# Keeping one dense tile in four of a layer's second product in memory, and loading it in the tail in place of computing it again

## The chip, the cores and the metric

One core of one Trainium2 chip runs the whole program. The metric is the device time of one execution in microseconds; the kernel before has 2760.11 us as the median of three runs.

## The reference

Two graph layers run over x, 100,000 nodes by 64 features, with 25,000 edges sorted by their target. Cut to what matters here:

```python
# L0, three sage layers; each is  mean of neighbours @ Wl.T + x @ Wr.T + b
h  = sage_conv(x, Wl0, Wr0, b0)                 # [100000, 128]
h0 = relu(batchnorm(h, g0, be0));  res = h0
h1 = sage_conv(h0, Wl1, Wr1, b1)                # [100000, 128]
h2 = relu(batchnorm(h1, g1, be1)) + res
x1 = layernorm(x + sage_conv(h2, Wl2, Wr2, b2)) # [100000, 64]
# L1: relational messages over the edges, self weight, bias
out = layernorm(x1 + messages / degree + x1 @ self_weight + bias)
```

The batch norm of layer 1 needs the mean and variance of h1 over all nodes before any h2 can be made. Nodes without an incoming edge ("dense" rows here, all nodes are treated as such first) need only the Wr products; the rows of nodes that are the target of an edge are computed apart and written over the result.

## The kernel before, in words

The 100,000 nodes are cut into 196 dense tiles of 512 nodes (the last has 160). A tile lies transposed in SBUF, features on the 128 partitions and nodes in the free dimension. The 25,000 edges are 49 groups of 512. The program is a row of blocks, each of which runs an own instruction stream on every engine, held together by semaphores; the order on an engine is the order in which its stream is written.

**Layer 1** (663 to 1143 us). One turn of `group(g)` takes one edge group and the four dense tiles d = 4g to 4g+3. For each tile TensorE makes the first product (`first_pair`, two tiles at a time), ScalarE turns it into h0 (`relu_dense`), SyncE stores h0 to `h0_dense`, TensorE multiplies h0 by Wr1 (`second_dense`, L1473) into `pH1`, which is a single PSUM bank, and VectorE takes the tile's statistics from it (`stats_dense`, L1577), after which the bank is free for the next tile (`d_stats`). The product itself is thrown away. Between these, the edge rows of a later group are loaded (`load_rows`, L1376 on SyncE), completed by four gathers of GpSimd (L1439), transposed (L1480), and summed by target (`runs.keep`, L214, on VectorE; `runs.scale`, L219, on ScalarE).

**The tail** (from 1844 us) comes after the batch norm is known. `DenseRows` walks through the same 196 tiles again: h0 and a transposed x are loaded eight tiles ahead (`load_h0`, `load`, L1877 and L1873), both issued by ScalarE; TensorE makes the product with Wr1 again, scaled by the batch norm (`second`, L1894, tile `dH1`); VectorE makes h2 from it in one instruction (`residual`, L1985), as max(product, -shift) + h0; TensorE then multiplies x and h2 by the last weights (`third`, L1905 and L1909). That max form leaves h2 short by the shift of the batch norm, and so the shift's image is added to x (`shift_rows`, L1950, on ScalarE, 256 columns). ScalarE then takes sums of squares for two layer norms (`squares`, L1942, 16 instructions) and their roots (L1975), VectorE scales (L1992, L2000, L2011), and SyncE stores.

One call of `dense.scalar(d)` on ScalarE holds, in this order: the two loads for tile d+7, the squares of tiles d-1 and d-3, a root, and `shift_rows` of tile d+4. The tail's outer loop over steps G calls it once per step in the first 60 steps (the relational messages run beside it, with gathers on GpSimd at L2499 and a layer norm on ScalarE, L2581 and L2576), and three times per step after that (the sums of the second graph layer run beside it). In a three-tile step the first call is followed by the normalising of a message group (L2581), and after the third comes the root at L2576, for which VectorE first has to finish its own three tiles and the aggregate at L2627 and L2630. `tiles(G, ...)` sets which tiles a step has: 60+3k, 61+3k and 62+3k.

## Time and profile before

| what | value |
|---|---|
| median of 3 runs | 2760.11 us (2756.62 to 2760.66) |
| the profiled execution | 2763.92 us, span 2761.9 us |
| TensorE busy | 2371.9 us (86%) |
| VectorE busy | 1854.1 us (67%) |
| ScalarE busy | 1378.4 us (50%) |
| GpSimd busy | 1732.6 us (63%) |
| moved by DMA | 554.88 MB |
| granted clock, mean | 0.963 |

The span is the time from the first to the last instruction that the profiler saw, and the execution's own time is 2.0 us longer. Busy shares are averages over stages that are limited by different things, so the tail and layer 1 have to be read apart. A chain of waits shows which engine's work ended last at each moment; an engine in it is one that a saving would have to touch.

### The profile page before, as it was taken

Reading aid. Unit: us, or ns where it says so; the run is one execution under the profiler, and the core shown is the slowest. Engines: PE = TensorE matmul, PEld = TensorE weight load, DVE = VectorE, ACT = ScalarE, POOL = GpSimd, SP = SyncE. Lnnn points to the kernel's source line nnn. Section 1 sums busy time; section 2 is a strip of 40 time slices with the busy share of each in tenths; the row PEclk is TensorE's granted clock in tenths of the full one; section 3 lists DMA queues with packets and bytes.
Section 4 is the critical chain, followed back from the end, with each engine's and each line's share of the span. In section 5 each row is a group of like instructions: output and inputs, shape, how many; then the busy total and the mean of one; then the engine's idle time right before and its main releaser. Section 6 shows DMA issues by size and latency. Waiting matters only on the chain. (4 is left out here: it accounts for less than half of the span.)

```text
span 2761.9 us, 56006 instructions
## 1 busy us (share of the span) xinstructions
PE 2371.9 (86%) x13955; PEld 1750.8 (63%) x13955; DVE 1854.1 (67%) x6299; ACT 1378.4 (50%) x5453; POOL 1732.6 (63%) x1824
## 2 busy tenths in 40 slices
PE   2798999887999999788969999967777899999995
PEld 1786878784555555433427777755555677777775
DVE  2555656664555555455567888858887788888885
ACT  0111111113555555444434555538888777777773
POOL 0877776763666666477216776657777477777534
PEclk9999999998999999999989999979999999999996
DMA  4675766775888888688756777756666666666651
GB/s 151 188 210 143 209 173 193 203 196 165 277 275 275 275 275 274 206 240 236 211 158 219 233 231 231 223 165 170 176 179 168 171 192 190 186 182 185 187 155 57
DMA packets 544539, 554.88 MB, mean 201 GB/s; under 512 B 173850, under 2 KB 388089, under 8 KB 543379
## 3 DMA queue, kind: packets, MB, share of 16 engines
q1 hardware_dynamic: 345969, 340.35, 39.9%
q10 hardware_dynamic: 143520, 150.69, 17.6%
q0 software_dynamic: 54848, 61.56, 10.2%
q8 instruction: 75, 1.23, 0.2%
q14 instruction: 127, 1.04, 0.1%
HBM read 338.40 MB, written 215.16 MB: 200 GB/s over the span
## 5 line engine op out<-in xcount | busy, mean ns | idle before, releaser
L954 ACT ACTIVATE sums_xT<-sums_pRel,b_pair 128x256 f32<-128x256 f32 x196 | 92.8, 474 | 481.5 <-PE sums_pRel L1018 477.4
L1577 DVE BATCH_NORM_STATS2 statD<-layer_pH 128x512 f32 (+1 forms) x196 | 136.6, 697 | 217.8 <-PE layer_pH L1473 217.8
L2523 POOL DMA_INDIRECT out<-tail_M,out_idx x196 | 197.4, 1007 | 130.3 <-issue 124.8
L2145 POOL DMA_INDIRECT u_by_rel<-layer_ue,rel_pos x196 | 206.9, 1056 | 110.8 <-issue 108.0
L2499 POOL DMA_INDIRECT tail_A<-agg,tail_ue x228 | 219.3, 962 | 91.0 <-issue 73.4
L1439 POOL DMA_INDIRECT layer_Z<-agg,layer_idx x196 | 188.0, 959 | 133.3 <-DMA layer_Z<-x_src 79.0
L937 POOL DMA_INDIRECT sums_Z<-in_x,sums_dst_i x196 | 205.4, 1048 | 82.2 <-issue 62.0
L1909 PEld LDWEIGHTS tail_pU<-U_h,tail_dh 128*128 128x128 f32 x1568 | 240.4, 194 | 21.7
L2511 POOL DMA_INDIRECT tail_M<-msg_by_rel,rel_pos x196 | 192.4, 982 | 89.1 <-issue 55.8
L1909 PE MATMUL tail_pU<-U_h,tail_dh 128*128 128x128 f32 x1568 | 241.4, 277 | 0.0
L1905 PE MATMUL tail_pU<-U_x,tail_xT 128*128 128x256 f32 (+1 forms) x784 | 238.2, 386 | 1.2 <-DVE tail_dh L1985 1.2
L1894 PE MATMUL tail_dH<-tail_dh,tail_Wr1s 128*128 128x512 f32 x392 | 212.0, 624 | 31.3 <-DVE tail_dh L1985 27.9
L925 POOL DMA_INDIRECT sums_xs<-in_x,sums_src_i x196 | 198.2, 1011 | 60.1 <-issue 59.8
L1473 PE MATMUL layer_pH<-layer_h0d,Wr1T 128*128 128x512 f32 x392 | 214.4, 629 | 6.3 <-DVE statD L1577 1.3
L1942 ACT ACTIVATE tail_sq<-tail_pU 128x64 f32<-128x64 f32 (+1 forms) x784 | 162.9, 220 | 86.0 <-issue 80.5
L1905 PEld LDWEIGHTS tail_pU<-U_x,tail_xT 128*128 128x128 f32 (+1 forms) x784 | 135.8, 194 | 96.0 <-issue 90.7
L1942 ACT ACTIVATE tail_sq<-tail_y 128x64 f32<-128x64 f32 (+1 forms) x784 | 191.1, 263 | 0.0
L1664 POOL DMA_INDIRECT A_pre<-agg,slot_idx x148 | 140.0, 946 | 70.4 <-issue 48.6
L2000 DVE SCALAR_TENSOR_TENSOR tail_y<-tail_pU,tail_dr,biasC_row 128x64 f32<-128x64 f32 (+1 forms) x784 | 168.4, 277 | 6.9
L219 ACT ACTIVATE layer_agg_out<-layer_run_kept,weight_col 128x128 f32<-128x128 f32 x196 | 78.7, 402 | 180.9 <-DVE layer_run_kept L214 178.3
L1985 DVE SCALAR_TENSOR_TENSOR tail_dh<-tail_dH,tail_shift,tail_dh 128x512 f32<-128x512 f32 x196 | 145.1, 740 | 32.4 <-PE tail_dH L1894 32.2
L1942 ACT ACTIVATION_READ_ACCUMULATOR tail_sq<-tail_y 128x1 f32 (+1 forms) x784 | 163.2, 208 | 0.0
(374 smaller groups left out, 6519.8 us busy)
## 6 DMA issues: line engine op xcount, KB each, us to landing
h_dense<-layer_h0d SPq DMA_DIRECT2D x195, 256.0 KB
tail_dh<-h_dense ACTq DMA_DIRECT2D x187, 256.0 KB
layer_run_dst_tile<-dst_flat SPq DMA_DIRECT2D x98, 256.0 KB
h_dst<-bn_h SPq DMA_DIRECT2D x98, 256.0 KB
sums_xd<-in_x SPq DMA_DIRECT2D x195, 128.0 KB
xT_dense<-sums_xT ACTq DMA_DIRECT2D x195, 128.0 KB
layer_xT<-xT_dense SPq DMA_DIRECT2D x195, 128.0 KB
out<-tail_o SPq DMA_DIRECT2D x195, 128.0 KB
```

What stands on the lines that cost most here:

```text
L925: eng.indirect_dma_start(xs[:, slot, j, 0:IN], None, x, bass.IndirectOffsetOnAxis(ap=src_i[:, t:t + 1], axis=0))\
L937: eng.indirect_dma_start(Z[:, slot, j, 0:IN], None, x, bass.IndirectOffsetOnAxis(ap=dst_i[:, t:t + 1], axis=0))\
L1439: eng.indirect_dma_start(Z[:, slot, j, IN:P], None, agg0, bass.IndirectOffsetOnAxis(ap=idx[:, slot, j:j + 1], axis=0))\
L1473: eng.matmul(pH1[:, 0:w], Wr1T[:], h0d[:, slot % 4, 0:w], start=True, stop=True).then_inc(d_h1, 1)
L1894: eng.matmul(self.pH1[:, slot % 2, 0:w], self.Wr1s[:], self.h0[:, slot, 0:w], start=True, stop=True)\
L1905: eng.matmul(bank[:, h * 256:(h + 1) * 256], self.xT[:, slot, h * p:(h + 1) * p], U_x[:], start=True, stop=False)
L1909: ins = eng.matmul(bank[:, q * P:(q + 1) * P], self.h2[:, slot % 4, (2 * k + h) * p:(2 * k + h + 1) * p], U_h[:], start=False, stop=k == 1)
L1942: ins = eng.activation(junk[0:p, d % 2, q, :], rows[:, q, :], ACT.Square, accum_out=self.sum[0:p, at_slot, norm, q:q + 1])
L2145: eng.indirect_dma_start(u_by_rel, bass.IndirectOffsetOnAxis(ap=rel_pos[:, t:t + 1], axis=0), ue[:, slot, j, :], None).then_inc(scattered[ ...
L2499: eng.indirect_dma_start(A[:, slot, j, :], None, agg2, bass.IndirectOffsetOnAxis(ap=ue[:, slot, j, OUT:].bitcast(I32), axis=0))\
L2511: eng.indirect_dma_start(M[:, t, :], None, msg_by_rel, bass.IndirectOffsetOnAxis(ap=rel_pos[:, t:t + 1], axis=0))\
L2523: eng.indirect_dma_start(out, bass.IndirectOffsetOnAxis(ap=out_idx[:, t:t + 1], axis=0), M[:, t, :], None, bounds_check=N_NODES - 1, oob_i ...
```

## The change

In layer 1, VectorE copies `pH1` of the first tile of each group of four into a new buffer `h1d` ahead of the statistics, and SyncE stores it (49 stores of 256 KB to `h1_dense`), after the four h0 stores of the group and ahead of the load of the next rows. In the tail, tiles with d % 4 == 0 ("kept") are no longer multiplied by Wr1. Their h1 is loaded by ScalarE as a third load; ScalarE makes the batch norm and relu in one activation of 512 columns, in the place where it shifted x; VectorE adds h0. Since this form has the shift in it, x is not shifted for that tile.

```diff
@@ layer 1, SyncE, group()
                         store_dense(g * J + j, j)
+                    eng.wait_ge(h1d_ready, g + 1)
+                    eng.dma_start(at(h1_dense, g), h1d[:, slot, :]).then_inc(h1d_stored[slot], 16)
@@ layer 1, VectorE
+                def copy_dense(d, slot, turn):
+                    eng.wait_ge(d_h1, d + 1)
+                    eng.wait_ge(h1d_stored[slot], 16 * turn + 16)
+                    eng.tensor_copy(h1d[:, slot, :], pH1[:]).then_inc(h1d_ready, 1)
...
+                        if j == KEPT_H1:
+                            copy_dense(d, slot, turn)
                         stats_dense(d)
@@ tail, class DenseRows
+            def kept(self, d):
+                return d % J == 0
+            def load_h1(self, eng, d, slot):
+                eng.dma_start(self.h1[:, slot // J, :], at(h1_dense, d // J)).then_inc(self.h1_loaded[slot // J], 16)
             def second(self, eng, d, slot, turn):
+                if self.kept(d):
+                    return
             def shift_rows(self, eng, d, slot, turn):
                 eng.wait_ge(self.loaded[slot], 16 * turn + 16)
+                if self.kept(d):
+                    eng.wait_ge(self.h1_loaded[slot // J], 16 * turn + 16)
+                    eng.activation(self.h1[:, slot // J, :], self.h1[:, slot // J, :], ACT.Relu, bias=SH1, scale=SC1)\
+                        .then_inc(self.shifted, 1)
+                    return
             def scalar(self, eng, d, slot):
                         self.load_h0(eng, d - 1 + self.SLOTS, (slot - 1) % self.SLOTS)
+                        if self.kept(d - 1 + self.SLOTS):
+                            self.load_h1(eng, d - 1 + self.SLOTS, (slot - 1) % self.SLOTS)
             def residual(self, eng, d, slot):
+                if self.kept(d):
+                    n = slot % self.SLOTS
+                    eng.wait_ge(self.h0_loaded[n], 16 * (d // self.SLOTS) + 16)
+                    eng.wait_ge(self.shifted, d + 1)
+                    if d >= 4:
+                        eng.wait_ge(self.u_done, d - 3)
+                    eng.tensor_tensor(self.h2[:, slot % 4, :], self.h1[:, n // J, :], self.h0[:, n, :], ALU.add)\
+                        .then_inc(self.h2_ready, 1)
+                    return
-                eng.wait_ge(self.second_done, d + 1)
+                eng.wait_ge(self.second_done, d - d // J)
```

The order of instructions shows where these land. On VectorE in layer 1, one group of the loop reads before (the rows behind the message copy; `run_kept` is the running sum by target, `statD` the statistics):

```order
L1577 BN_STATS statD<-layer1_pH1 128x6
L214 COPY layer1_run_kept<-layer1_run_sums 128x128
L1577 BN_STATS statD<-layer1_pH1 128x6
L193 TENSOR_TENSOR layer1_run_S<-layer1_run_dst_tile,dst_col 128x512
L214 COPY layer1_run_kept<-layer1_run_sums 128x128
```

and now, with all lines of the file some places further down:

```order
L1587 COPY layer1_h1d<-layer1_pH1 128x512
L1592 BN_STATS statD<-layer1_pH1 128x6
L214 COPY layer1_run_kept<-layer1_run_sums 128x128
L1592 BN_STATS statD<-layer1_pH1 128x6
L193 TENSOR_TENSOR layer1_run_S<-layer1_run_dst_tile,dst_col 128x512
```

The copy stands ahead of the first statistics of the group, and so also ahead of the running sum behind them.

On ScalarE in the tail with one tile per step, one step and the start of the next read before (`x1T` and `x1` belong to the messages, `sq1` and `sq2` are the squares):

```order
L1975 ACTIVATE tail_dstd<-tail_dsum,eps_col 128x8
L1950 ACTIVATE tail_xT<-tail_xT,tail_shift 128x256
L2572 ACTIVATE tail_x1T<-tail_pR 128x256
L2581 ACTIVATE tail_x1<-tail_A,tail_std 128x64 x4
L2576 ACTIVATE tail_std<-tail_mv 128x4
L1873 DMA tail_xT<-xT_dense 128x256
L1877 DMA tail_dh0<-h0_dense 128x512
L1942 ACTIVATE tail_sq1,tail_dsum<-tail_pU 128x64 x4
```

and now, in a step whose tile has d % 4 == 0, with the start of the next:

```order
L2012 ACTIVATE tail_dstd<-tail_dsum,eps_col 128x8
L1981 ACTIVATE tail_dh1<-tail_dh1,bn 128x512
L2619 ACTIVATE tail_x1T<-tail_pR 128x256
L2628 ACTIVATE tail_x1<-tail_A,tail_std 128x64 x4
L2623 ACTIVATE tail_std<-tail_mv 128x4
L1892 DMA tail_xT<-xT_dense 128x256
L1896 DMA tail_dh0<-h0_dense 128x512
L1903 DMA tail_dh1<-h1_dense 128x512
L1972 ACTIVATE tail_sq1,tail_dsum<-tail_pU 128x64 x4
```

The activation of 512 columns took the place of the shift of 256, and a third load stands between the root and the squares of the next step. On the other three steps of four one or both of these are absent.

## Rows read from the trace of the kernel before

**Rows 1.** Busy time per stage (columns: window, length, each engine's busy us with its instructions, granted clock, DMA share, GB/s).
```profile
663.00:1143.00 480.00, 472.20 (x2037) 257.37 (x2036) 261.24 (x535) 276.50 (x486) 299.79 (x346) 1.00 0.83 269
1875.00:2139.00 264.00, 188.03 (x1207) 145.07 (x1208) 212.45 (x1004) 220.43 (x1217) 195.83 (x204) 0.98 0.65 176
2190.00:2680.00 490.00, 461.21 (x2861) 381.39 (x2860) 411.21 (x1628) 371.52 (x2401) 339.55 (x343) 1.00 0.63 185
```

**Rows 2.** Chain that ended last, tail with one tile per step (columns: start us, length us, what).
```profile
1959.95 1.88 ACT tail_sq L1942 x16
...
1962.12 0.49 ACT tail_xT L1950
...
1964.20 0.20 ACT tail_std L2576
...
1964.58 0.47 ACTq L1877
...
1965.10 1.88 ACT tail_sq L1942 x16
```

**Rows 3.** Chain that ended last, tail with three tiles per step, one step.
```profile
2465.76 1.88 ACT tail_sq L1942 x16
...
2468.72 1.03 ACT tail_M L2581 x4
...
2469.75 1.76 ACT tail_sq L1942 x16
...
2472.51 1.88 ACT tail_sq L1942 x16
...
2476.76 0.20 ACT tail_std L2576
...
2477.14 0.47 ACTq L1877
...
2477.65 1.88 ACT tail_sq L1942 x16
```

**Rows 4.** Timeline of layer 1, VectorE and TensorE's weight loads (start us, length, instruction, idle before it).
```profile
898.78 0.70 DVE L1577 BATCH_NORM_STATS2 statD<-layer_pH 128x512 f32 x1 [0.87 <-PE layer_pH L1473]
...
899.59 0.30 PEld L1473 LDWEIGHTS layer_pH<-layer_h0d,Wr1T 128*128 128x128 f32 x2 [0.32 <-issue]
...
900.87 0.70 DVE L1577 BATCH_NORM_STATS2 statD<-layer_pH 128x512 f32 x1 [1.20 <-PE layer_pH L1473]
...
901.48 0.27 DVE L214 COPY layer_run_kept<-layer_run_sums 128x128 f32<-128x128 f32 x1
...
902.15 0.30 PEld L1473 LDWEIGHTS layer_pH<-layer_h0d,Wr1T 128*128 128x128 f32 x2 [0.76 <-issue]
```

**Rows 5.** Timeline of layer 1: last gather of a group, and the transposes of its rows.
```profile
903.47 0.95 POOL L1439 DMA_INDIRECT layer_Z<-agg,layer_idx  x1 [0.31 <-issue]
...
908.72 0.60 PE L1480 MATMUL layer_pZT<-ident,layer_Z 128*128 128x128 f32 x4
```

**Rows 6.** Chain that ended last, end of the one-tile steps.
```profile
2142.37 11.81 DMA tail_A<-agg,tail_ue
```

**Rows 7.** Groups by line, whole span (line, engine, op, names, shapes, count | busy us, mean ns | idle before).
```profile
L1581 DVE COPY layer_msg<-layer_pM 128x512 f32<-128x512 f32 x49 | 33.3, 679 | 10.6 <-PE layer_pM L1492 10.6
...
L2254 ACT ACTIVATE layer_h2t<-layer_h1t,bn 128x512 f32<-128x512 f32 x49 | 39.4, 803 | 0.0
...
L2317 DVE TENSOR_TENSOR layer_h2t<-layer_h2t,layer_h0t 128x512 f32<-128x512 f32 x49 | 33.6, 685 | 1.4 <-ACT layer_h2t L2254 1.4
...
L1985 DVE SCALAR_TENSOR_TENSOR tail_dh<-tail_dH,tail_shift,tail_dh 128x512 f32<-128x512 f32 x196 | 145.1, 740 | 32.4 <-PE tail_dH L1894 32.2
```

**Rows 8.** Groups by line, three-tile steps (2190 to 2680 us).
```profile
L1894 PE MATMUL tail_dH<-tail_dh,tail_Wr1s 128*128 128x512 f32 x246 | 132.3, 619 | 28.8 <-DVE tail_dh L1985 27.9 <-issue 0.3
```

**Rows 9.** Waits, three-tile steps (waiter, what it waited for: us in total, times, longest).
```profile
DVE tail_run_R L262 <- DMA tail_run_dst_tile<-dst_flat: 32.2, 34, 2.3
...
PE tail_dH L1894 <- DVE tail_dh L1985: 27.9, 43, 1.6
```

More of the change, by code:

```diff
@@ L400, in gnn_program @@
     h0_dense = scratch("h0_dense", [D_GROUPS + 1, P, GROUP])
+    h1_dense = scratch("h1_dense", [E_GROUPS, P, GROUP])
     xT_dense = scratch("xT_dense", [D_GROUPS + 1, P, GROUP // 2])
@@ L1348, in gnn_program @@
             h0d = sb("h0d", [P, 4, GROUP])
+            h1d = sb("h1d", [P, 2, GROUP])
+            h1d_ready, h1d_stored = sem("h1d_ready"), ring("h1d_stored")
             Z = sb("Z", [P, 2, J, P])
@@ L1366, in gnn_program @@
             LAST = E_GROUPS - 1
+            KEPT_H1 = 0
             assert E_GROUPS * J == D_GROUPS + 1
@@ L1424, in _ @@
                 for slot in range(2):
+                    eng.wait_ge(h1d_stored[slot], 16 * len(range(slot, E_GROUPS, 2)) + 16)
                     eng.wait_ge(h0_stored[slot], 16 * len(range(slot, E_GROUPS, 2)) + 16)
@@ L1572, in _ @@
                 runs.start_vector(eng)
+                for i in range(2):
+                    eng.sem_inc(h1d_stored[i], 16)
+                def copy_dense(d, slot, turn):
+                    eng.wait_ge(d_h1, d + 1)
+                    eng.wait_ge(h1d_stored[slot], 16 * turn + 16)
+                    eng.tensor_copy(h1d[:, slot, :], pH1[:]).then_inc(h1d_ready, 1)
                 def stats_dense(d):
@@ L1839, in __init__ @@
                 self.h0 = sb("dh0", [P, self.SLOTS, GROUP])
+                self.h1 = sb("dh1", [P, self.SLOTS // J, GROUP])
+                self.h1_loaded = ring("d_h1_loaded", self.SLOTS // J)
                 self.h2 = sb("dh2", [P, 4, GROUP])
@@ L1882, in start_sync @@
                     self.load(eng, d, d)
+                    if self.kept(d):
+                        self.load_h1(eng, d, d)
             def store(self, eng, d, slot):
@@ L1983, in residual @@
                 w = 4 * self.rows_of(d)
-                eng.wait_ge(self.second_done, d + 1)
+                if self.kept(d):
+                    n = slot % self.SLOTS
[7 more added lines that the diff above has]
+                eng.wait_ge(self.second_done, d - d // J)
                 eng.scalar_tensor_tensor(self.h2[:, slot % 4, 0:w], self.pH1[:, slot % 2, 0:w], self.shift[:, 2:3],
```

## The prediction

> **What bounds the kernel now.** I read the busy times by stage first, then the chain of waits in each stage that the change touches, and only then single instructions. Three stretches matter. In layer 1 TensorE is busy for 472 of 480 us [rows 1]: whatever makes it wait there costs its full length. In the tail with one tile per step TensorE has only 188 of 264 us. In the tail with three tiles per step it has 461 of 490 us (94%), and one would take it for the bound and expect that products left out are time won. The chain of waits says otherwise, and this is the reading on which the forecast rests.
>
> With one tile per step the chain stays on ScalarE, from squares to squares in 1965.10 - 1959.95 = 5.15 us [rows 2]: 16 square instructions (1.88), root, shift of x (0.49), message copy and norm, the root of the message norm (0.20), then the two loads that ScalarE issues itself, then squares again. The loads are in the chain because the sequencer that issues them can dispatch no squares meanwhile: L1877 runs from 1964.58 and the squares start at 1965.10.
>
> With three tiles per step the chain is ScalarE's too, 2477.65 - 2465.76 = 11.89 us per step [rows 3], with one piece on VectorE (the aggregate for which the root at 2476.76 waits). TensorE isn't in it. It is almost full, but it is what waits: 27.9 us of idle time in L1894 ended by VectorE's residual [rows 9]. A second chain of nearly the same length runs beside it, VectorE's work plus the load of the target row: VectorE waited 34 times, 32.2 us, for that load [rows 9].
>
> **The change, part by part.**
>
> *Layer 1, the copy.* VectorE copies 128x512 from PSUM; the same form takes 679 ns [rows 7]. A long VectorE instruction makes room for the next some 0.09 us before its end (statistics at 900.87 last 0.70, the running sum starts 0.61 later [rows 4]), so the statistics of tile 4g come 0.59 us later. VectorE has time (261 of 480 us), but `pH1` is one bank, and TensorE may start tile 4g+1 only after them. How much slack is there? The statistics end at 901.57 and TensorE's load starts at 902.15: 0.58 us. Of these a release itself takes some: statistics that end at 899.48 release a load at 899.59, 0.11 us [rows 4]. Slack 0.47, so 0.59 - 0.47 = 0.12 us per group. Taken over 49 groups 6 us. In every second group of the unrolled loop the copy needs no address arithmetic ahead of it and may start up to 0.1 us earlier; I take **5 us**, with bounds of 2 and 15 (the copy and the statistics not overlapping at all, 0.68 - 0.47 = 0.21, and a wait of its own of 0.11 ahead of the copy: 0.32 per group).
>
> *Layer 1, the store.* SyncE issues a 256 KB store ahead of the load of the next rows, on whose landing GpSimd's four gathers wait. DMA engines are busy 83% of the time at 269 GB/s here [rows 1], so 256 KB take about 0.8 us of a full machine. On top, the running sum behind the copy comes 0.6 us later, and ScalarE's scaling, its relus and the stores that follow them slide by part of that. So the gathers come about 1.2 us later. The last gather is issued until 904.42 and TensorE turns its rows at 908.72 [rows 5], a margin of 4.3 us that has to hold the transfer too. No row shows how long that transfer takes here; the nearest one, in the tail, shows 11.8 us for a gather in a long line [rows 6]. Bounds: 0 (all fits) and 1.2 us per group without any cover, 58 us. TensorE never waited for these rows before, so I take a value near the lower end, a stall of some 0.5 us in a group out of five: **5 us**. Running low on cover is the weakest part of my sum.
>
> *Tail, one tile per step.* A kept tile costs ScalarE two things. The third load: L1877's 0.47 plus the gap to what follows, 1965.10 - 1964.58 = 0.51 us [rows 2], all of it in the chain. And the relu of 512 columns: 803 ns in the same form, SBUF to SBUF with scale and bias from pointers [rows 7], in place of 0.49 for the shift [rows 2]: 0.31 us, in the chain. Together 0.82 us per four tiles. Between tiles 1 and 57 there are 15 of each, 12.3 us. At the end of this part ScalarE waits for gathers that land late [rows 6], and such waits shrink when ScalarE is later: **9.5 us**, bounds 7 and 13. The Trainium skill (ScalarE: Activation LUTs, Step-by-step: what each stage is for) has one element per cycle, 0.833 ns, whatever the function. By that the 256 more columns would be 0.21 us instead of 0.31, and this term 11 us instead of 12.3 before the deduction; the rows decide.
>
> *Tail, three tiles per step.* The three calls of a step differ. Ahead of the second one the loads lie under the message norm: ScalarE executes 1.03 us of L2581 after its last load was issued [rows 3], so a third load is hidden. Ahead of the first and third they are exposed: squares start 0.51 us after L1877 is issued (2477.14 to 2477.65). The relu is the reverse: after the first call it delays the message norm by 0.31; after the second it runs beside the load issues, after the third beside the wait for VectorE's aggregate. Kept tiles fall on the three calls in turn (3 and 4 have no common divisor). Loads: 32, of which two thirds exposed, 21 x 0.51 = 10.9 us. Relus: 33, one third exposed, 11 x 0.31 = 3.4 us. Sum 14.3. Where the second chain (the load of the target row) was the later of the two, its waits take up a part: **11.5 us**, bounds 5 and 16.
>
> *TensorE.* Every kept tile drops two matmuls of L1894; 246 of them take 132.3 us, so 1.08 us a tile at most, for part of it lies beside the neighbours' matmuls [rows 8]. I cost it at nothing, since the work that covers it is ScalarE's 11.89 us. *VectorE's residual*: an add of two SBUF tiles, 685 ns, for 740 [rows 7], 0.05 us less, not in ScalarE's part of the chain. Its new waits (the activation four calls earlier, `third` four tiles earlier) are long over. The two further loads that SyncE issues at the tail's start precede nothing that is waited for first. The other transfers: 12.8 MB more each way in 555.
>
> Sum: 5 + 5 + 9.5 + 11.5 = 31 us. Against the profiled execution (span 2761.9, own time 2763.92) that is 2795; its own time is 0.14% above the median, so for the median 2760.11 + 31 = 2791. I say 2790.
>
> **The rivals.**
>
> *TensorE was the bound in the three-tile steps after all* (faster). For it: 94% busy, by far the fullest engine, and the target-row chain holds VectorE rather than ScalarE in some steps. Against it: it is in no piece of the chain in [rows 3] and waits for VectorE. If it held, 34 kept tiles x 1.08 = 37 us come off at most, layer 1 and the one-tile steps still cost 19.5, and the time is 2760 + 19.5 - 37 = 2743. It decides once less than about half of TensorE's saved microsecond per tile meets a wait of TensorE's own.
>
> *ScalarE's additions are mostly absorbed.* For it: two chains of almost equal length, so part of each addition meets a wait that exists anyway; the message norm covers more than I think. Then the tail gives some 8 us in all, layer 1 5: 2773.
>
> *Layer 1 turns into a transfer bound.* For it: 83% busy DMA before 10% more bytes, and a queue in which the rows' load stands last. Against it: no wait of TensorE for rows so far. If each group stalls for 0.6 us, 29 us instead of 5: 2815. The Trainium skill (DMA: Bandwidth & Descriptors, Queues, rings and completion order) says that each DMA engine serves the queue rows that have work in turn, packet by packet; by that the gathers of GpSimd lose a share whenever SyncE's or ScalarE's row has more to send, in the tail as well, where the 11.8 us of [rows 6] would grow. Nothing in the sum uses that sentence.
>
> **How the numbers follow.** The forecast (2775 to 2803 by its bounds): 0.68. Absorbed, 2764 to 2775: 0.12. Transfer bound, above 2803: 0.12. TensorE bound, under 2755: 0.05. All cancel, within 0.2% (5.5 us, about what a measurement of this kernel can tell from no change): 0.03. For eight in ten I take 2768 to 2808. Slower by over 0.2% 0.91, within 0.2% 0.04, faster 0.05.
>
> **What would show it.** In layer 1: L1473's weight loads waiting for the statistics in 49 places by about 0.12 us, the stage longer by 5 us or, if the store hurts, TensorE's transposes L1480 waiting for gathers. One-tile steps: the interval of squares 5.15 in two steps of four, about 5.46 in one and 5.66 in another. Three-tile steps: TensorE's busy time down by some 30 us with its idle time up by more, and 12.2 us per step. I am wrong if the three-tile steps get shorter, if the third load costs the chain nothing, or if layer 1 grows by more than 20 us.

## The result

The changed kernel takes 2790.98 us (median of 4 runs, 2785.74 to 2794.44), the kernel before on the same chip 2758.36 us (4 runs, 2751.96 to 2760.66). The ratio is 1.012, 95% interval 1.009 to 1.015: slower by 1.2%, 33 us. The forecast was 2790 us, 31 us over the kernel before. The profiled execution of the changed kernel took 2793.89 us, its span 2792.2 us.

The busy times of the profile page, after:

```profile
PE 2360.4 (85%) x13857; PEld 1749.2 (63%) x13857; DVE 1878.5 (67%) x6348; ACT 1386.9 (50%) x5453; POOL 1739.5 (62%) x1824
```

TensorE has 98 matmuls less and is busy 11.5 us less; VectorE, with its 49 copies, is busy 24.4 us more. The span is 30.3 us longer than the 2761.9 of before. The same three stages as in [rows 1], after (window, length, each engine's busy us with its instructions, granted clock, DMA share, GB/s):

```profile
663.00:1148.00 485.00, 473.90 (x2038) 257.76 (x2036) 289.70 (x584) 271.92 (x486) 302.87 (x345) 1.00 0.90 292
1878.00:2154.00 276.00, 200.37 (x1205) 156.44 (x1204) 212.74 (x1016) 224.12 (x1220) 199.82 (x204) 0.91 0.66 181
2208.00:2711.00 503.00, 438.87 (x2791) 370.91 (x2790) 410.78 (x1631) 380.96 (x2403) 340.35 (x340) 1.00 0.67 196
```

Layer 1 needs 485 us where it needed 480, with TensorE still full. In the steps with three tiles TensorE was busy for 461 of 490 us and now is for 439 of 503: its work went down and the stretch got longer. The waits of that last stretch, after (waiter, what it waited for: us in total, times, longest):

```profile
PE tail_dH L1924 <- DVE tail_dh L2032: 34.7, 29, 2.4
DVE tail_run_R L262 <- DMA tail_run_dst_tile<-dst_flat: 20.1, 27, 2.0
```

Beside [rows 9], TensorE waits more for VectorE's residual (34.7 us) although there are fewer products, and 19.2 us more for the new one, L2028. VectorE waits 12 us less for the target row, which looks like the part that the forecast wanted the second chain to take up. It isn't shown, for the kernel layer1_alone (below), whose tail is unchanged, waits as little: between roots 69 and 186 the kernel before has 30.9 us of this wait, layer1_alone 16.9 and the changed kernel 18.4.

**Where it went.** I compare lengths of stages, from one event to another, because the start of layer 1 lay between 654 and 667 us in the profiled executions of this study, before anything that the change touches. "Layer 1" is first to last statistics; the tail is measured from the start of one of ScalarE's roots L2012 (L1975 before) to that of another; there is one per tile, and they are counted from 1.

| | before | after | |
|---|---|---|---|
| layer 1 | 476.8 | 481.2 | +4.4 |
| root 1 to root 54 (one tile per step) | 277.5 | 289.0 | +11.5 |
| root 54 to root 69 | 62.5 | 66.3 | +3.8 |
| root 69 to root 186 (three tiles per step) | 470.3 | 482.5 | +12.2 |

*Layer 1.* VectorE and TensorE's weight loads, after (start us, length, instruction, idle before it):

```profile
903.54 0.69 DVE L1587 COPY layer_h1d<-layer_pH 128x512 f32<-128x512 f32 x1 [1.19 <-PE layer_pH L1480]
904.15 0.69 DVE L1592 BATCH_NORM_STATS2 statD<-layer_pH 128x512 f32 x1
...
904.96 0.30 PEld L1480 LDWEIGHTS layer_pH<-layer_h0d,Wr1T 128*128 128x128 f32 x2 [0.88 <-issue]
```

The copy delays the statistics by 0.61 us, they end at 904.84, and TensorE's next load follows 0.12 us behind their end, where it was 0.58 us before: the slack of [rows 4] is used up, as worked out. The period of a group was 9.81 us; it is now 9.83 and 9.93 in turn (medians), since the loop is unrolled twice and has two bodies. That is 3.4 us over 48 groups. The remaining 1 us are groups in which TensorE waited for gathered rows, which it never did in the trace of before:

```profile
PEld layer_pZT L1487 <- DMA layer_Z<-agg,layer_idx: 3.4, 7, 1.1
PE layer_pZT L1487 <- DMA layer_Z<-agg,layer_idx: 1.8, 3, 0.9
```

*One tile per step.* The chain that ended last, around a kept tile, after (start us, length, what):

```profile
1940.85 1.88 ACT tail_sq L1972 x16
...
1946.02 1.88 ACT tail_sq L1972 x16
...
1948.19 0.79 ACT tail_dh L1981
...
1950.67 0.47 ACTq L1896
...
1951.17 0.46 ACTq L1903
...
1951.67 1.88 ACT tail_sq L1972 x16
```

From 1940.85 to 1946.02 are 5.17 us, as before. The step with the relu and the third load takes 5.65. The third load is there with its full price (squares 0.50 us after L1903 is issued). But relu and load together should have made 0.82, and make 0.48. Both stand in one interval of squares here, since call d ends with the relu of tile d + 4 and the next call begins with the third load of tile d + 8. So the relu costs nothing in this interval, and the experiment no_third_load shows why (below). The prediction had put the two into two different steps, of 5.46 and 5.66 us; that was a misreading of the order.

The granted clock of this stretch fell from 0.98 to 0.91: TensorE was at the lower of its two levels (0.5, 1.2 GHz) for 51 of the 271 us from root 4 to root 54, against 10 of 261. Where that happens the chain runs over TensorE, here in the same stretch further on:

```profile
2017.31 1.11 PE tail_dH L1924 x2
2018.42 0.85 PE tail_pU L1935 x2
2019.27 0.85 PE tail_pU L1939 x4
...
2021.63 0.34 ACTq L1892
```

Two products on `tail_pU` take 0.85 us in this piece (L1935); at the full clock, in another kernel below, they take 0.43 (L1905 there).

*Three tiles per step.* One step of the chain, after, with a third load at the head of the third call:

```profile
2491.07 1.88 ACT tail_sq L1972 x16
...
2495.06 1.76 ACT tail_sq L1972 x16
...
2497.35 0.49 ACT tail_dh L1981
...
2497.87 0.45 ACTq L1903
...
2498.37 1.88 ACT tail_sq L1972 x16
...
2503.55 1.88 ACT tail_sq L1972 x16
```

The step takes 12.48 us instead of 11.89 [rows 3]: L1903 delays the squares by 0.50 us. Between roots 69 and 186 TensorE was busy for 441.9 us before and for 420.7 after; its idle time grew by more, from 28 to 62 us.

### The profile page after: what moved, and what is told of

It is laid out like the page before. It is cut to its first block and busy times, and to the rows that moved or that the text cites. A ratio compares the mean times of both kernels' runs of the same rounds, so it can differ in the third digit from the quotient of the medians.

```text
span 2792.2 us, 56102 instructions
## 1 busy us (share of the span) xinstructions
PE 2360.4 (85%) x13857; PEld 1749.2 (63%) x13857; DVE 1878.5 (67%) x6348; ACT 1386.9 (50%) x5453; POOL 1739.5 (62%) x1824
## 5 line engine op out<-in xcount | busy, mean ns | idle before, releaser
L1446 POOL DMA_INDIRECT layer_Z<-agg,layer_idx x196 | 195.3, 997 | 136.6 <-DMA layer_Z<-x_src 83.1
L1939 PEld LDWEIGHTS tail_pU<-U_h,tail_dh 128*128 128x128 f32 x1568 | 250.9, 201 | 24.7
L1935 PE MATMUL tail_pU<-U_x,tail_xT 128*128 128x256 f32 (+1 forms) x784 | 250.7, 403 | 11.5 <-DVE tail_dh L2032 11.2
L1939 PE MATMUL tail_pU<-U_h,tail_dh 128*128 128x128 f32 x1568 | 250.1, 284 | 0.0
L1924 PE MATMUL tail_dH<-tail_dh,tail_Wr1s 128*128 128x512 f32 x294 | 165.2, 645 | 61.4 <-DVE tail_dh L2032 36.4
L1935 PEld LDWEIGHTS tail_pU<-U_x,tail_xT 128*128 128x128 f32 (+1 forms) x784 | 137.5, 201 | 89.1 <-issue 80.2
L1972 ACT ACTIVATION_READ_ACCUMULATOR tail_sq<-tail_pU 128x1 f32 (+1 forms) x784 | 156.6, 204 | 0.1
```

What stands on the lines that cost most here:

```text
L1446: eng.indirect_dma_start(Z[:, slot, j, IN:P], None, agg0, bass.IndirectOffsetOnAxis(ap=idx[:, slot, j:j + 1], axis=0))\
L1935: eng.matmul(bank[:, h * 256:(h + 1) * 256], self.xT[:, slot, h * p:(h + 1) * p], U_x[:], start=True, stop=False)
L1939: ins = eng.matmul(bank[:, q * P:(q + 1) * P], self.h2[:, slot % 4, (2 * k + h) * p:(2 * k + h + 1) * p], U_h[:], start=False, stop=k == 1)
L1972: ins = eng.activation(junk[0:p, d % 2, q, :], rows[:, q, :], ACT.Square, accum_out=self.sum[0:p, at_slot, norm, q:q + 1])
```

## The experiments

Each was timed beside the kernel before on the same chip. The lengths are those of the table above; in brackets, behind the length from root 4 to root 54, stand the us of it in which TensorE was at the lower clock. The row of the kernel before has the lengths of its one profile and the median of the runs beside most experiments (2756.8 to 2757.1 us; 2759.5 beside kept_third_tile). Each kernel has one profile.

| kernel | median us | ratio, 95% | layer 1 | roots 4 to 54 (low) | roots 69 to 186 |
|---|---|---|---|---|---|
| before | 2757 | 1 | 476.8 | 261.2 (10) | 470.3 |
| after | 2790.98 | 1.012 (1.009 to 1.015) | 481.2 | 271.1 (51) | 482.5 |
| layer1_alone | 2760.84 | 1.0023 (1.0009 to 1.0037) | 482.7 | 262.9 (20) | 467.2 |
| tail_alone | 2783.61 | 1.0099 (1.0085 to 1.0114) | 476.4 | 277.1 (65) | 481.9 |
| second_kept | 2788.0 | 1.0114 (1.0099 to 1.0128) | 482.4 | 273.8 (44) | 482.3 |
| no_third_load | 2770.7 | 1.0052 (1.0039 to 1.0065) | 480.7 | 270.8 (44) | 472.6 |
| relu_only | 2766.93 | 1.0036 (1.0019 to 1.0053) | 481.2 | 265.6 (24) | 471.2 |
| h1_load_on_sync | 2780.9 | 1.0082 (1.0063 to 1.0101) | 481.4 | 268.2 (34) | 475.0 |
| before_loads_on_sync | 2768.79 | 1.0043 (1.0027 to 1.0059) | 476.8 | 253.2 (3) | 485.0 |
| after_loads_on_sync | 2770.9 | 1.0048 (1.0032 to 1.0064) | 482.3 | 254.4 (31) | 485.0 |
| before_mask_early | 2753.45 | 0.9985 (0.9972 to 0.9998) | 476.9 | 266.3 (36) | 465.4 |
| before_sync_mask | 2703.02 | 0.9805 (0.9782 to 0.9828) | 476.8 | 253.5 (3) | 427.9 |
| after_sync_mask | 2703.37 | 0.9809 (0.9784 to 0.9834) | 480.7 | 254.1 (25) | 425.9 |
| kept_third_tile | 2706.82 | 0.9816 (0.9793 to 0.984) | 485.9 | 253.2 (31) | 425.7 |

**layer1_alone: the copy and the store without the tail.** From the changed kernel:

```diff
             def kept(self, d):
-                return d % J == 0
+                return False
...
-                eng.wait_ge(self.second_done, d - d // J)
+                eng.wait_ge(self.second_done, d + 1)
```

> Layer 1 with the copy and the store of the kept product, the tail as in the kernel before (the stored product is never read). The theory: half of the unrolled groups wait 0.12 us more for TensorE's next product, and a few groups wait for the gathered rows; the last statistics of layer 1 and the end both come about 5 us later (ratio 1.002), and nothing else moves. The rival: the 5 us found in layer 1 are absorbed by waits in layer 2 and the relation stage, and the whole 30 us come from the tail; then the end moves by under 2 us (ratio 1.000 to 1.001). A second rival: the 117 stores disturb transfers after layer 1 too, and the end moves by 10 us or more.

(The stores are 49; the figure in that text is a slip.) Measured: 3.8 us over the kernel before, ratio 1.0023 (1.0009 to 1.0037); layer 1 lasts 5.9 us longer, the two bodies again 9.83 and 9.93 us, and TensorE's transposes and their weight loads waited 8 and 13 times for gathers, 3.6 and 6.6 us. The first theory holds for the total. After layer 1 the one-tile steps are 1.7 us longer, with 10 us more at the lower clock, and the steps with three tiles 3.1 us shorter, in a tail that nobody changed; the second rival, 10 us or more, is out.

**tail_alone: the tail without the copy and the store.** The tail's third load reads `h0_dense` instead.

```diff
-                    eng.wait_ge(h1d_ready, g + 1)
-                    eng.dma_start(at(h1_dense, g), h1d[:, slot, :]).then_inc(h1d_stored[slot], 16)
...
-                        if j == KEPT_H1:
-                            copy_dense(d, slot, turn)
...
-                eng.dma_start(self.h1[:, slot // J, :], at(h1_dense, d // J))
+                eng.dma_start(self.h1[:, slot // J, :], at(h0_dense, d))
```

> The tail of the changed kernel (third load, relu in place of the shift, no second product for every fourth tile), with layer 1 as in the kernel before: nothing is copied or stored there, and the tail's third load reads the first product's rows instead, so the values differ and the work is the same. The theory: the price of the tail stands alone, about 25 us (one-tile steps +10, steps with three tiles +12 to +13, the steps between +1.5): ratio 1.009 to 1.010. The rival: part of the tail's price comes from its later start or from the stores of layer 1 that are in flight, and the tail alone costs under 20 us.

Measured: 26.5 us, ratio 1.0099 (1.0085 to 1.0114). With layer 1's 3.8 us that makes 30.3 of the changed kernel's 33: the two parts add up within what the runs can tell, and the rival of a tail that pays for layer 1's stores is out.

**second_kept: TensorE gets its work back.** The kept tile's second product is made again and not read.

```diff
             def second(self, eng, d, slot, turn):
-                if self.kept(d):
-                    return
...
                     eng.wait_ge(self.shifted, d + 1)
+                    eng.wait_ge(self.second_done, d + 1)
...
-                eng.wait_ge(self.second_done, d - d // J)
+                eng.wait_ge(self.second_done, d + 1)
```

> The changed kernel, but TensorE still makes the second product of the kept tile, and the residual waits for it and does not read it: the only thing put back is TensorE's work. The theory of the clock: in the one-tile steps of the changed kernel the granted clock falls to its lower level some 15 times instead of 4 because TensorE has less to do; with the product back the mean granted clock from the 4th to the 54th tile is 0.96 to 0.98 again and those steps are about 3.4 us shorter than in the changed kernel, while the steps with three tiles last as long as in the changed kernel, since TensorE's saving was worth nothing there: 2 to 4 us faster than the changed kernel over all. The rival: the clock falls because VectorE and ScalarE are later, whatever TensorE does; then the clock stays at 0.91 and the one-tile steps do not get shorter. A second rival: the dropped product did pay a part of the price back in the steps with three tiles; then this kernel is slower than the changed one by some us there (up to 29 tiles times 0.43 us, 12 us).

Its steps with three tiles:

```profile
2215.00:2697.00 482.00, 444.20 (x2742) 366.13 (x2740) 393.79 (x1562) 364.65 (x2301) 328.61 (x329) 1.00 0.68 197
```

The products are back, and the stretch lasts 482.3 us as it does without them (482.5). This settles the chief question of the prediction: TensorE's saving was worth nothing here, and the second rival of this experiment is refuted. The theory of the clock failed: with the product back TensorE was still at the lower level for 44 us and the one-tile steps were not shorter.

**no_third_load: relu without the load.** The edit:

```diff
-                        if self.kept(d - 1 + self.SLOTS):
-                            self.load_h1(eng, d - 1 + self.SLOTS, (slot - 1) % self.SLOTS)
...
-                    eng.wait_ge(self.h1_loaded[slot // J], 16 * turn + 16)
+                    eng.wait_ge(self.h1_loaded[slot // J], 16)
```

> The changed kernel without the third load after the first two: ScalarE still applies relu, on rows that stay in the two buffers, so the values of the kept tiles are wrong and everything else is the same. The theory: the issue of the load stands in ScalarE's chain once in four tiles; one-tile steps give back 0.50 us for each kept tile (13 of them, 6.5 us) and the steps with three tiles 0.51 to 0.55 in two steps of three (some 21 tiles, 10 to 11 us): 16 to 18 us less than the changed kernel, ratio to the kernel before about 1.005. The rival: relu, 0.31 us longer than the shift, carries the larger part, and 8 us or less come back.

Measured: 2770.7 us, ratio to before 1.0052 (1.0039 to 1.0065). That is 20 us less than the changed kernel, or 19 if each is taken by its excess over the kernel before beside it (13.6 and 32.6 us). In the steps with three tiles 9.9 us come back, as the theory said. In the one-tile steps the theory said 6.5, and from root 4 to root 54 only 0.3 came. The interval with the relu is 5.16 us without the load and 5.64 with it (medians where the clock was full), so the issue is gone from it; others became longer, with TensorE at the lower level for 44 us. So what the load costs in the one-tile steps can be read in the chain, but this experiment doesn't give it back. ScalarE's timeline in two successive one-tile steps of this kernel, the first with a shift, the second with a relu (start us, length, instruction; ACTq is what its sequencer issues):

```profile
1955.49 0.49 ACT L1985 ACTIVATE tail_xT<-tail_xT,tail_shift 128x256 f32<-128x256 f32 x1
...
1956.15 1.42 ACT L2626 ACTIVATE tail_x<-tail_A,tail_std 128x64 f32<-128x64 f32 x4
...
1957.58 0.33 ACTq L1892 DMA_DIRECT2D tail_xT<-xT_dense  x1
...
1958.49 0.22 ACT L1972 ACTIVATE tail_sq<-tail_pU 128x64 f32<-128x64 f32 x1 [0.71 <-issue]
...
1960.65 0.80 ACT L1981 ACTIVATE tail_dh<-tail_dh,bn 128x512 f32<-128x512 f32 x1
...
1961.62 1.42 ACT L2626 ACTIVATE tail_x<-tail_A,tail_std 128x64 f32<-128x64 f32 x4
1962.75 0.33 ACTq L1892 DMA_DIRECT2D tail_xT<-xT_dense  x1
...
1963.63 0.22 ACT L1972 ACTIVATE tail_sq<-tail_pU 128x64 f32<-128x64 f32 x1 [0.49 <-issue]
```

With the shift the sequencer issues its first load at 1957.58, when the norm L2626 has ended; with the relu it issues it at 1962.75, while the norm runs until 1963.04. It had not been held by the norm but by VectorE's aggregate, which the root L2621 waits for and which comes 5.17 us after the one of the step before, no later than without the relu. So the relu's 0.31 us push the norm into time in which ScalarE's arithmetic stood idle during the issues (0.71 us before the squares with the shift, 0.49 with the relu). The squares start 5.14 us apart. The issues are the path, the arithmetic beside them was not. Nothing is lost in this interval; the root ends 0.19 us later, though, and the next interval, which then runs over VectorE, takes 5.23 us (median at the full clock). In the changed kernel, with the third load, the next interval is 5.16. A chain of waits names one of two paths of the same length.

**relu_only: neither the load nor the saving.** It is no_third_load with second_kept's edit on top.

> The changed kernel without the third load after the first two (relu works on rows that stay in the buffers, so the kept tiles' values are wrong), and with TensorE making the kept tile's second product again, unused: in the tail only the relu in place of the shift is left. Layer 1 is as in the changed kernel. What is asked is the granted clock in the one-tile steps, which was low in about 13 stretches both with the product put back alone and with the load taken out alone, against 4 and 6 in the two kernels whose tail is unchanged. The theory of TensorE's density (either a product less or a longer step is enough): with neither, the low stretches are 3 to 6 again, the one-tile steps from the 4th to the 54th tile last 261 to 263 us, and this kernel is 2 to 4 us faster than the one without the third load alone. The rival: relu itself, or the new residual of VectorE, is what brings the clock down; then some 13 stretches stay and the one-tile steps last 270 us. For the total: the relu in the steps with three tiles (0.31 us after the first call, 11 times) and layer 1's 5 us stay, 7 to 12 us over the kernel before, ratio 1.003 to 1.004.

Measured: 9.9 us over the kernel before, ratio 1.0036 (1.0019 to 1.0053), as expected, and 471.2 us for roots 69 to 186. The one-tile steps last 265.6 us with 24 us at the lower clock, between theory and rival: fewer than the 44 of no_third_load, nearly as many as the 20 of layer1_alone, whose tail is unchanged. See the last section for what stays open.

**h1_load_on_sync: the same transfer, issued by another engine.** ScalarE's line goes, and SyncE has it in its loop over the tiles:

```diff
-                        if self.kept(d - 1 + self.SLOTS):
-                            self.load_h1(eng, d - 1 + self.SLOTS, (slot - 1) % self.SLOTS)
...
                     for d in tiles(G, 4):
+                        n = d - 1 + dense.SLOTS
+                        if d >= 1 and n < dense.n and dense.kept(n):
+                            eng.wait_ge(dense.u_done, d)
+                            dense.load_h1(eng, n, n % dense.SLOTS)
```

> The changed kernel with the third load issued by SyncE instead of ScalarE, the same transfer at nearly the same moment. The theory: what the third load costs is its issue in ScalarE's chain and not its 64 KB... the transfer; 10 to 16 us less than the changed kernel, the same as with the load left out, ratio to the kernel before about 1.005. The rival: the transfer itself delays the other loads, and nothing comes back; ratio 1.011.

(The transfer is of 256 KB; the figure in that text is a slip.) Measured: 10 us less than the changed kernel, or 9 by the excess over the kernel before; ratio to before 1.0082 (1.0063 to 1.0101). The theory's ratio of 1.005 lies outside this interval: by the total, about half of the 19 us that leaving the load out gave came back. By the lengths it is more. The steps with three tiles give back 7.5 of the 9.9 us, and the steps from root 4 to 54 give 2.9 where leaving the load out gave 0.3; the profiled execution also had its layer 1 start at 666.9 us, 9 later than no_third_load's, ahead of any difference between the two. So at least about half of the third load's price is its issue in ScalarE's stream, and the greater part in the steps with three tiles; how much the transfer costs by itself stays open. What remains in the steps with three tiles, 2.4 us, goes with longer waits of VectorE for the target row, 36.6 us against 19.4 in no_third_load, but two kernels with an unchanged tail differ nearly as much (30.9 and 16.9). The Trainium skill says (DMA: Bandwidth & Descriptors, Rules for kernel authors) that spreading transfers over the issuing engines saves nothing but the sequencer's issue time. The trace agrees in that the issue time is saved, and in this kernel it isn't small: 0.50 us each in a chain that has no slack.

**before_loads_on_sync: all loads out of ScalarE's stream.** This is the kernel before; ScalarE's two lines go, and SyncE has them:

```diff
                     for d in tiles(G, 4):
+                        n = d - 1 + dense.SLOTS
+                        if d >= 1 and n < dense.n:
+                            eng.wait_ge(dense.u_done, d)
+                            dense.load(eng, n, n % dense.SLOTS)
+                            dense.load_h0(eng, n, n % dense.SLOTS)
                         if dense.exists(d - 4):
```

> The kernel before, with all of the tail's dense loads issued by SyncE (after the same signal of TensorE, ahead of the store of that tile) instead of ScalarE. The theory that ScalarE's issues stand in the chain: one-tile steps shorten by up to the 0.71 us for which ScalarE stands idle there (up to 35 us over 50 tiles), and the steps with three tiles by at most 28 us, since TensorE is busy for 442 of their 470 us; together 25 to 60 us faster than before, ratio 0.978 to 0.991. The rival: SyncE issues them too late behind its waits for the stores and for other loads, the rows arrive late, and nothing is gained or it is slower.

Measured: 12 us slower than before, ratio 1.0043 (1.0027 to 1.0059). The theory's numbers failed in both stages. The one-tile steps did shorten, by 8.0 us and not by 35: a step takes 5.03 us instead of 5.17. Its chain, one step:

```profile
1945.21 0.43 DVE tail_msg L2655
...
1946.19 0.88 PE tail_dH L1894 x2
1947.09 0.75 DVE tail_dh L1982
...
1948.20 0.64 DVE tail_y L1997 x3
...
1949.70 0.21 ACT tail_std L2578
...
1950.24 0.43 DVE tail_msg L2655
```

A loop through VectorE and TensorE of 5.03 us stood 0.14 us behind ScalarE's. That would also explain why the lower clock costs anything in the changed kernel: TensorE is part of a loop that is nearly as long as the chain, and the piece from 2017.31 above shows the chain on it.

The steps with three tiles got 14.7 us longer. Their chain:

```profile
2306.77 0.34 SPq L1887
...
2307.16 5.57 DMA tail_run_dst_tile<-dst_flat
...
2312.75 1.27 DVE tail_run_R L262 x4
```

SyncE stores a step's last tile (L1887), then issues the load of the target row for the selection of the next step, and VectorE waits for it: 77.2 us in 39 waits, against 30.9 us in 32 in the same stretch of the kernel before. The row came late already; with more transfers ahead of it on SyncE it ended last in every step. The rival (something comes late behind SyncE's waits) was right, but what came late was not a dense load.

**after_loads_on_sync: the same with the change in it.** The same edit in the changed kernel, with the third load behind the two.

> The changed kernel with all three loads of the tail issued by SyncE. If the issues are out of ScalarE's chain, the change is left with its 5 us in layer 1 and the relu's 0.31 us in some steps, and TensorE's dropped products (0.43 us each, 29 of them in the steps with three tiles) can pay where TensorE has become the bound. The theory: between 10 us slower and 10 us faster than the kernel before with its loads on SyncE; the steps with three tiles tell: shorter than there by up to 12 us if TensorE is the bound, longer by 3 us if it is not. The rival: a third transfer costs as it did, and it is 20 us or more slower than the kernel before with its loads on SyncE.

Measured: 2.1 us slower than before_loads_on_sync, ratio to before 1.0048 (1.0032 to 1.0064). Roots 69 to 186 take the same 485.0 us in both, since the target row bounds both. In the one-tile steps a kept tile's step is shorter now (4.39 us instead of 5.03, median where the clock was full), because the dropped product lies in the loop that bounds; the sum from root 4 to 54 is still 254.4 against 253.2, with 31 us at the lower clock against 3. So the saving is real where TensorE is in the loop; that the lower clock took it back is what the two numbers suggest, and no run separates it.

**before_mask_early: the row's load ahead of the stores.** One move in SyncE's program of the kernel before:

```diff
                 for G in range(STEPS):
                     g = G - FIRST_SUM
+                    if in_sum(g) and in_sum(g + 2):
+                        eng.wait_ge(runs.selected, (J + 1) * g + J + 1)
+                        runs.load(eng, g + 2, g % 2)
                     for d in tiles(G, 4):
...
-                        if in_sum(g):
-                            eng.wait_ge(runs.selected, (J + 1) * g + J + 1)
-                            runs.load(eng, g + 2, g % 2)
```

> The kernel before with one move: SyncE issues the load of the next targets' row (the tile that the selection matrices are made from) at the head of a step, instead of behind the step's three stores; its condition, that the selection before last is done, is met there already. With the dense loads on SyncE, the selection waited for that load in all 39 steps with three tiles, 77.2 us in total, against 30.9 us in 32 steps in the kernel before, and the chain ran store, load, selection. The theory: these waits go; ScalarE's chain, which ends next, gives part of it back: 5 to 25 us faster than before, ratio 0.991 to 0.998. The rival: ScalarE's chain ends everywhere at the same time, and nothing is won (0.998 to 1.001).

Measured: 3.4 us faster, ratio 0.9985 (0.9972 to 0.9998): by the median in the rival's range, with an interval that reaches into the theory's. The waits for the row are gone from the steps with three tiles, which are 4.9 us shorter (1.8 shorter than in layer1_alone, with the same tail as before); ScalarE's chain, next, kept the rest.

**before_sync_mask: both moves.** The edits of before_loads_on_sync and before_mask_early together.

> The kernel before with both moves: all dense loads of the tail on SyncE, and the load of the next targets' row at the head of the step. The theory that the late row alone made the dense loads on SyncE slower in the steps with three tiles: these steps fall from 485 us to between TensorE's 446 us of work and 465 us, the one-tile steps stay at 253 us, and the total is 15 to 35 us under the kernel before (2722 to 2742, ratio 0.987 to 0.994). The rival: the dense loads themselves come late or disturb, the steps stay above 475 us and the total above that of the kernel before.

Measured: 2703.02 us, 54 less than before, ratio 0.9805 (0.9782 to 0.9828): 12 us slower by the one move, 3 us faster by the other, 54 us faster by both. The direction is the theory's, the size beyond its range; its lower bound, TensorE's 446 us of work, was no bound. The stretch of the steps with three tiles, and a part of its chain:

```profile
2187.00:2615.00 428.00, 428.00 (x2734) 360.03 (x2732) 386.80 (x1562) 351.27 (x2304) 325.43 (x320) 1.00 0.69 203
```

```profile
2403.09 0.86 PE tail_dH L1894 x2
2403.95 0.43 PE tail_pU L1905 x2
2404.38 0.44 PE tail_pU L1909 x4
...
2405.71 2.18 PE tail_pR L277 x20
```

Here TensorE really is the bound: 428 of 428 us, and nothing else in the chain. Nearly the same matmuls (2748 against 2734) counted as 446 us in before_loads_on_sync, where TensorE waited between them: busy time in these records is no measure of the least time that the work needs. The weight loads tell the headroom better: 365 of 470 us (78%) in the kernel before, 360 of 428 (84%) here. The Trainium skill (Perfetto Trace Analysis, Identifying the Most-Contended Engine) advises against matmul busy time for this and for the share of the weight loads; these two executions agree.

**after_sync_mask: both moves, with the change.**

> The changed kernel with both moves. With ScalarE's issues and the late row out of the chain, what remains of the change is 5 us in layer 1, the relu, and what the dropped products are worth. The theory that TensorE ends next in the steps with three tiles: 29 or 30 products of 0.43 us that are no longer made there are 12 us, of which 5 to 12 show; the one-tile steps stay level (a kept tile's step 4.39 us instead of 5.03, lost again to the lower clock in other steps): 0 to 8 us faster than the kernel before with both moves. The rival: VectorE's chain ends next, which the change leaves as long or makes longer; then it is 3 to 10 us slower than that kernel.

```profile
2187.00:2615.00 428.00, 415.21 (x2711) 355.89 (x2709) 387.91 (x1572) 356.40 (x2303) 324.77 (x321) 1.00 0.74 222
```

Measured: 2703.37 us, 0.35 from before_sync_mask. The change takes TensorE down from 428 to 415 us, and the stretch from root 69 to 186 shortens by 2.0 us only: ScalarE, whose squares lead the chain again, is as long. Of the 13 us two show, where the theory had 5 to 12 and the rival a loss; what ends next is ScalarE's chain and neither TensorE's nor VectorE's. Layer 1 costs 3.9, roots 54 to 69 give 2.8.

**kept_third_tile: the copy where there is room.** From after_sync_mask, the third tile of a group is kept instead of the first:

```diff
-            KEPT_H1 = 0
+            KEPT_H1 = 2
...
                         if more and j == 3:
+                            runs.select(eng, g + 1, *later(slot, turn, 1, 2), which=(1,))
                             copy_message(g + 1, (slot + 1) % 2)
...
-                        if more and j in (1, 2):
-                            runs.select(eng, g + 1, *later(slot, turn, 1, 2), which=(j - 1,))
+                        if more and j == 1:
+                            runs.select(eng, g + 1, *later(slot, turn, 1, 2), which=(0,))
...
-                return d % J == 0
+                return d % J == 2
...
-                eng.wait_ge(self.second_done, d - d // J)
+                eng.wait_ge(self.second_done, d + 1 - (d + 2) // J)
```

> The changed kernel with both moves of SyncE's loads, and with another tile of each group kept: the third instead of the first. In layer 1 the copy stands behind the third tile's product, where VectorE is done 1.03 us before TensorE needs the bank again (0.59 us behind the first), and one half of the next selection is made after the sums are kept instead of before. The theory that the copy cost layer 1 its 0.12 us in half of the groups only by where it stood: the statistics of layer 1 last 477 to 479 us instead of 480.7 to 482.7, and this kernel is 1 to 4 us faster than the changed one with both moves (2699 to 2702), less than the total can tell and to be read in layer 1's length. The rival: the stores beside the gathers are what costs, wherever the copy stands; then layer 1 lasts 480 us or longer again.

Measured: 2706.82 us, ratio to before 0.9816 (0.9793 to 0.984), not told from after_sync_mask by the total. The period of a group is back at 9.81 us in both bodies (median), so the copy's 0.12 us did come from where it stood. But the theory's 477 to 479 us for layer 1 failed; it lasted 485.9 us, longer than in any other kernel:

```profile
PEld layer_pZT L1487 <- DMA layer_Z<-agg,layer_idx: 9.9, 16, 4.2
PE layer_pZT L1487 <- DMA layer_Z<-agg,layer_idx: 6.8, 9, 4.0
```

Ten groups took over 10 us and one 15.04, with TensorE waiting for gathered rows. The rival was right about the length: waits for gathers cost too, and in this one profile more than the copy. They come in every kernel with the stores and in none without them. Whether a group of 15 us comes in every execution isn't known from it.

## Why the prediction came out as it did

The total was within 1 us, and that is partly luck: layer 1 was put 6 us too high (10, measured 4.4), the tail 6 us too low (21, measured 27.5), the two cancelled, and one step in the tail was wrong. The range of 2775 to 2803 was called that of the bounds, but the bounds of the four terms add up to 14 and 102 us, so 2774 to 2862; the upper end was a choice.

- *TensorE isn't the bound, and its saving is worth nothing*: right, and shown by second_kept (482.3 against 482.5 us). It held for this kernel's order of loads only: in before_sync_mask TensorE is the bound.
- *Layer 1, the copy, 5 us*: right in place and mechanism (the single bank `pH1`), 3.4 us in size, since one body of the loop lost only 0.02 us.
- *Layer 1, the store, 5 us*: the mechanism is there (TensorE waits for gathers), too large by the trace of the changed kernel, where it is 1 us. The other kernels with the copy on the first tile had 480.7 to 482.7 us, so 0.5 to 2.5. This was named the weakest part, and it is what varies most.
- *One tile per step, 9.5 us*: 11.5 measured from root 1 to 54. The load's 0.51 us in the chain is right (0.50). **The step that failed is the relu: "0.31 us, in the chain".** It was read off a chain that passes through the norm, while the loads were held by VectorE's aggregate at the same moment. It costs nothing there. The stretch grew as much all the same: 13 kept tiles between roots 4 and 54 at 0.49 us are 6.4 of the 9.9 us, and 3.5 go with 41 us more at the lower clock, which the prediction did not have at all. How far the change brings the lower clock isn't shown, since unchanged tails had 10 to 36 us of it, and without the load the stretch was as long. The 2.8 us taken off for late gathers did not show either: the gather of [rows 6] takes 11.92 us in the changed kernel and 11.81 before, and the stretch that holds it, root 54 to root 69, grew by 3.8.
- *Three tiles per step, 11.5 us*: 12.2 measured between roots 69 and 186. The load was put at 10.9 us and gives 9.9 when taken out; the relu at 3.4, and 2.3 us stay without the load (472.6 against 470.3; two unchanged tails differ by 3 us between themselves). The part that the second chain was to take up isn't shown. From root 54 to 69 another 3.8 us came, of which the sum had nothing.
- The rivals: "absorbed" and "transfer bound" didn't come; of the second there is a small part in the trace (ten waits for gathers).

## What to carry to other kernels

Before work is moved off an engine that looks full, put the work of that engine aside in thought and ask whether the chain gets shorter; here two products per kept tile were traded for a DMA issue in the one instruction stream that had no slack. An issue of 0.5 us counts like arithmetic when it stands in the chain's sequencer, and arithmetic counts for nothing when it lies beside the issue. And when two moves each look useless or harmful alone, look at what ends next in each: the late row hid what the issues cost, the issues hid what the late row cost, and both together were worth 2%.

## What the hardware showed that was not expected

- The granted clock in the one-tile steps isn't the kernel's alone. Three kernels whose one-tile part is the same (before, layer1_alone, before_mask_early) had 0.98, 0.96 and 0.93 there, 10, 20 and 36 us at the lower level, and 261.2, 262.9 and 266.3 us of length. Kernels with the change or parts of it in the tail had 24 to 65 us at the lower level, the two kernels with steps of 5.03 us and all products 3 each. Fewer products, longer steps and the relu were tried as the cause one by one; none brings it back to 10 alone, and with single profiles per kernel the cause stays open.
- Matmul busy time of the same products was 446 us with waits between them and 428 us without.
- The row of targets, a 256 KB load in 128 copies, took 3.9 to 5.2 us in the kernel before, where it was in the chain, and 3.9 to 5.6 us with the dense loads on SyncE: what differed was how often it ended last, more than how long it took.
